# Projecting and masking the first keys ahead of the first tokens in an attention and mixture-of-experts kernel

### What does this kernel compute?

```python
def attention(query, ctx):
    Q = heads(query @ Wq.T + bq); K = heads(ctx @ Wk.T + bk); V = heads(ctx @ Wv.T + bv)
    attn = softmax(einsum('bhqd,bhkd->bhqk', Q, K) * 8 ** -0.5)
    return merge(einsum('bhqk,bhkd->bhqd', attn, V)) @ Wo.T + bo

x = x + attention(layernorm(x), ctx)
t = layernorm(x)
e = argmax(t @ Wr + br)                      # one expert per token
h = gelu(gelu(t @ W1[e] + b1[e]) @ W2[e] + b2[e])
out = x + h @ W3[e] + b3[e]
```

### Which lines change?

The constants and the weights of queries, keys and values are now issued by ScalarE, and the tokens and contexts of the first three loads come first on SyncE. The first pair's keys are projected, copied out and masked (by VectorE) ahead of the tokens, with semaphores of their own. GpSimd builds the selectors `RowOne` in slot -3 and copies the token ids in slot 2; the additions of the output bias for the first four pairs move to slots -1, 0 and 1. The number and place of the `spin` matmuls differ, and some waits move from slot -2 to slot 0. At the end GpSimd no longer waits for the last six stores; SyncE's waits for them stay.

```diff
--- before.py
+++ after.py
@@ -146,7 +146,7 @@
         S = {}
         for name in """idle_set wqk_in small_in wv_in wo_in w_in tok_in lt_ready ones_ready tok_ready const_zero
                 ln_stats ln_rstd xn_ready bias_added xnT_ps xnT_sb kf_ready q_ps q_ready km_ready qm_ready v_ps v_sb
-                s_ps max_done shT_ps shT_sb st_ps exp_done pv_ps ot_sb d_ps on_ready e_ps oT_sb f_ps x2_ready
+                s_ps km_first k_first max_done shT_ps shT_sb st_ps exp_done pv_ps ot_sb d_ps on_ready e_ps oT_sb f_ps x2_ready
                 ln2_stats ln2_rstd x2n_ready x2T_ps x2T_sb lg_ps lg_in onehot_ready rk_ps rk_in pos_ready scattered scattered_late
                 c_ln c_ln2 c_rec c_lg c_at c_tab c_pow c_pow2 base_ready
                 tables pad_in passed
@@ -242,20 +242,17 @@
                 sp.dma_start(ctxs[:, a * P:b * P], ctxT[:, a * P:b * P]).then_inc(S[f"ctx_in{g}"], 16)
 
             tokens_in(0)
-            sp.dma_start(C[:], cst).then_inc(S["small_in"], 16)
-            sp.dma_start(WqkT[:, 1, :], wkT).then_inc(S["wqk_in"], 16)
             context_in(0)
-            sp.dma_start(WqkT[:, 0, :], wqT).then_inc(S["wqk_in"], 16)
-            sp.dma_start(Bqkv[:], bqkv).then_inc(S["wqk_in"], 16)
             tokens_in(1)
-            sp.dma_start(WvT[:], wvT).then_inc(S["wv_in"], 16)
             context_in(1)
+            tokens_in(2)
+            context_in(2)
             sp.dma_start(WoT[:], woT).then_inc(S["wo_in"], 16)
             sp.dma_start(Bo[:], bo).then_inc(S["wo_in"], 16)
             sp.dma_start(Wr[:], wr).then_inc(S["wo_in"], 16)
             sp.dma_start(Br[:], br).then_inc(S["wo_in"], 16)
             sp.dma_start(Tok[:], tok).then_inc(S["tok_in"], 16)
-            for g in range(2, len(LOADS)):
+            for g in range(3, len(LOADS)):
                 tokens_in(g)
                 context_in(g)
             for e in range(NE):
@@ -351,7 +348,10 @@
             def scores(n):
 
                 p = n // 2
-                W(pe, "km_ready", p + 1)
+                if p == 0:
+                    W(pe, "km_first", 1)
+                else:
+                    W(pe, "km_ready", p)
                 W(pe, "q_ready", p + 1)
                 for t in range(NG):
                     if t < 2:
@@ -424,10 +424,14 @@
                 ins.then_inc(S["xnT_ps"], 1)
 
             def keys_queries(p):
-                W(pe, "xnT_sb", p + 1)
                 W(pe, "v_sb", p - 1)
-                W(pe, f"ctx_in{load_of(2 * p)}", 16)
-                mm(psA[:, T:2 * T], WqkT[:, 1, :], ctxs[:, p * T:(p + 1) * T], start=True, stop=True)
+                if p:
+                    W(pe, "xnT_sb", p + 1)
+                    W(pe, f"ctx_in{load_of(2 * p)}", 16)
+                    mm(psA[:, T:2 * T], WqkT[:, 1, :], ctxs[:, p * T:(p + 1) * T], start=True, stop=True)
+                else:
+                    spin(3)
+                    W(pe, "xnT_sb", 1)
                 mm(psA[:, 0:T], WqkT[:, 0, :], xnT[:], start=True, stop=True).then_inc(S["q_ps"], 1)
 
             def values(v):
@@ -473,11 +477,16 @@
                     mm(psT[3][:, 0:P], Idle[:], Idle[:], start=True, stop=True)
 
             pe.wait_ge(S["idle_set"], 1)
-            spin(32)
+            spin(14)
             pe.wait_ge(S["small_in"], 16)
             pe.wait_ge(S["wqk_in"], 48)
+
+            pe.wait_ge(S["ctx_in0"], 16)
+            mm(psA[:, T:2 * T], WqkT[:, 1, :], ctxs[:, 0:T], start=True, stop=True).then_inc(S["k_first"], 1)
+            spin(3)
+            W(pe, "kf_ready", 1)
             for i in range(FIRST, NB):
-                if i == -2:
+                if i == 0:
                     pe.wait_ge(S["wv_in"], 16)
                     pe.wait_ge(S["wo_in"], 64)
                     pe.wait_ge(S["lt_ready"], 1)
@@ -512,8 +521,10 @@
 
                 if p is not None:
                     keys_queries(p)
-                if i == -4:
-                    spin(12)
+                if i in (-4, -2):
+                    spin(4)
+                if i == -1:
+                    spin(8)
                 if i % 2:
                     small(i)
 
@@ -649,17 +660,28 @@
                 p = pair_if(i, -4)
                 if p is not None:
                     W(act, "q_ps", p + 1)
-                    W(act, "km_ready", p - 2)
+                if p is not None and p > 0:
+                    if p == 3:
+                        W(act, "km_first", 1)
+                    W(act, "km_ready", p - 3)
                     A(Kf[:, p % 3, :], psA[:, T:2 * T], ACT.Identity, bias=Bqkv[:, 1:2]).then_inc(S["kf_ready"], 1)
+                if p is not None:
                     W(act, "qm_ready", p - 1)
                     W(act, "s_ps", 8 * (p - 1))
                     A(Qr[:, p % 2, :].bitcast(F32R), psA[:, 0:T], ACT.Identity, bias=Bqkv[:, 0:1])
                     A(Qf[:, p % 2, :], psA[:, 0:T], ACT.Identity, bias=Bqkv[:, 0:1]).then_inc(S["q_ready"], 1)
 
+            act.dma_start(C[:], cst).then_inc(S["small_in"], 16)
+            act.dma_start(WqkT[:, 1, :], wkT).then_inc(S["wqk_in"], 16)
+            act.dma_start(Bqkv[:], bqkv).then_inc(S["wqk_in"], 16)
+            act.dma_start(WqkT[:, 0, :], wqT).then_inc(S["wqk_in"], 16)
+            act.dma_start(WvT[:], wvT).then_inc(S["wv_in"], 16)
             act.wait_ge(S["small_in"], 16)
             nc.scalar.copy(LtOne[:].rearrange("p a b -> p (a b)"), C[:, C_LT:C_LT + 2 * P]).then_inc(S["lt_ready"], 1)
             act.wait_ge(S["wqk_in"], 48)
             act.wait_ge(S["ones_ready"], 2)
+            W(act, "k_first", 1)
+            A(Kf[:, 0, :], psA[:, T:2 * T], ACT.Identity, bias=Bqkv[:, 1:2]).then_inc(S["kf_ready"], 1)
             for i in range(FIRST, NB):
                 if seq(i):
                     exponentials(i, 0)
@@ -992,9 +1014,16 @@
             for i in range(FIRST, NB - 1):
                 if i == -2:
                     dve.wait_ge(S["wo_in"], 64)
-                    dve.wait_ge(S["ones_ready"], 4)
+                    dve.wait_ge(S["ones_ready"], 3)
                     dve.wait_ge(S["base_ready"], 1)
                 slot(i)
+                if i == -4:
+
+                    W(dve, "kf_ready", 1)
+                    for j in range(NJ):
+                        ins = V.tensor_scalar(Km[:, 0, j, :].bitcast(F32R), Kf[:, 0, :],
+                                              C[:, C_MASK + j:C_MASK + j + 1], 0.0, op0=ALU.mult, op1=ALU.add)
+                    ins.then_inc(S["km_first"], 1)
                 if i == NB - 4:
                     first_counts()
                 if i == NB - 3:
@@ -1041,11 +1070,16 @@
             pool.wait_ge(S["const_zero"], 1)
             G_.memset(PadTile[:, 2 * D:ROW].bitcast(I32), TOKENS).then_inc(S["const_zero"], 1)
             pool.wait_ge(S["small_in"], 16)
-            for j in range(NJ):
-                G_.tensor_scalar(RowOne[:, j, :].bitcast(F32R), C[:, C_ONE:C_ONE + P], C[:, C_JROW + j:C_JROW + j + 1], 0.0,
-                                 op0=ALU.mult, op1=ALU.add)
-            pool.wait_ge(S["tok_in"], 16)
-            G_.tensor_copy(Rows[:, :, 2 * D].bitcast(I32), Tok[:]).then_inc(S["ones_ready"], 1)
+
+            def selectors():
+                for j in range(NJ):
+                    ins = G_.tensor_scalar(RowOne[:, j, :].bitcast(F32R), C[:, C_ONE:C_ONE + P],
+                                           C[:, C_JROW + j:C_JROW + j + 1], 0.0, op0=ALU.mult, op1=ALU.add)
+                ins.then_inc(S["ones_ready"], 1)
+
+            def token_ids():
+                pool.wait_ge(S["tok_in"], 16)
+                G_.tensor_copy(Rows[:, :, 2 * D].bitcast(I32), Tok[:]).then_inc(S["tok_ready"], 1)
 
             def factors(g):
                 a, b = LOADS[g]
@@ -1100,6 +1134,8 @@
 
             def scatter(n):
                 W(pool, "pos_ready", n // 4 + 1)
+                if n == 0:
+                    W(pool, "tok_ready", 1)
                 G_.indirect_dma_start(
                     out=scratch, out_offset=bass.IndirectOffsetOnAxis(ap=pos[:, n:n + 1], axis=0),
                     in_=Rows[:, n, :], in_offset=None).then_inc(S["scattered" if n < 4 * QA else "scattered_late"], 16)
@@ -1113,7 +1149,7 @@
                 if rstd_load(i) is not None:
                     factors(rstd_load(i))
                 q, p, km, qm = pair_if(i, 6), pair_if(i, -5), pair_if(i, -3), pair_if(i, -2)
-                if km is not None:
+                if km:
                     key_masks(km)
                 if q is not None:
                     factors2(q)
@@ -1123,8 +1159,13 @@
                     query_masks(qm)
                 if q is not None:
                     normed2(q)
-                if p is not None:
-                    biased(p)
+
+                for b in {-5: [], -3: [], -1: [0], 0: [1], 1: [2, 3]}.get(i, [p] if p is not None else []):
+                    biased(b)
+                if i == -3:
+                    selectors()
+                if i == 2:
+                    token_ids()
```

(2 more changed lines are left out.)

### What does the profiler show before the change?

The page is one execution under the profiler, slowest core; times in us unless marked ns, Lnnn a source line. Parts: engine busy times, 40 slices in busy tenths (PEclk is TensorE's granted clock), DMA queues, the critical chain, the costliest instruction groups (busy, mean ns, idle before and its releaser), DMA issues.

```text
span 336.5 us, 11120 instructions
## 1 busy us (share of the span) xinstructions
PE 314.1 (93%) x3627; PEld 265.9 (79%) x3627; DVE 202.0 (60%) x650; ACT 207.4 (62%) x597; POOL 213.7 (64%) x359
## 2 busy tenths in 40 slices
PE   8769999999999999999998899999999999999980
PEld 8645767777777777777776689998999999999970
DVE  2073777777878888888788665486344443444410
ACT  2126777787676786777865855555656666566630
POOL 5775367766888989989974377856434445344441
PEclk9976999999999999999999999999999999999995
DMA  4999940000000100101011311223212122121100
GB/s 138 279 384 406 381 74 2 2 2 3 3 18 18 37 31 18 36 19 33 31 49 51 96 66 56 81 87 103 65 55 64 48 70 60 56 70 44 51 11 1
DMA packets 19166, 26.07 MB, mean 77 GB/s; under 512 B 3206, under 2 KB 14343, under 8 KB 19121
## 3 DMA queue, kind: packets, MB, share of 16 engines
q1 hardware_dynamic: 16336, 19.04, 18.3%
q0 software_dynamic: 2784, 6.45, 5.4%
HBM read 17.85 MB, written 7.95 MB: 77 GB/s over the span
## 4 chain that ended last, share of the span: by engine, by line
PE 79%; POOL 5%; issue 4%; DVE 3%; DMA 2%; SPq 2%; ACT 2%; POOLq 1%; ACTq 0%; DVEq 0%
PE bank L551 17%; PE bank L311 10%; PE bank L385 9%; PE bank L535 8%; PE bank L368 6%; PE bank L562 4%; PE bank L318 4%; PE bank L334 3%; PE bank L430 3%; PE bank L458 2%; PE bank L437 2%; PE bank L349 2%; PE bank L431 2%; DVE NM L745 2%; POOL scratch L1103 2%
## 5 line engine op out<-in xcount | busy, mean ns | idle before, releaser
L745 DVE TENSOR_REDUCE NM<-bank 128x4 f32<-128x512 f32 x128 | 84.5, 674 | 28.0 <-PE bank L368 27.9
L608 ACT ACTIVATE Ex<-bank 128x512 f32<-128x512 f32 x128 | 70.6, 613 | 33.7 <-PE bank L318 33.7
L551 PE MATMUL bank<-H,W2s 128*128 128x128 f32 x624 | 76.5, 276 | 0.0
L1152 POOL DMA_INDIRECT out<-OUT,G x39 | 39.1, 1004 | 56.5 <-DVE OUT L984 52.3
L551 PEld LDWEIGHTS bank<-H,W2s 128*128 128x128 f32 x624 | 72.7, 192 | 0.0
L968 DVE COPY Ws<-WAll 128x774 f32 x39 | 22.9, 587 | 62.9 <-PE bank L562 59.3
L703 ACT ACTIVATE H<-bank,Ws 128x128 f32<-128x128 f32 x78 | 28.7, 367 | 48.0 <-PE bank L551 48.0
L694 ACT ACTIVATE H<-bank,Ws 128x128 f32<-128x128 f32 x156 | 44.5, 368 | 4.9 <-PE bank L535 2.4
L535 PE MATMUL bank<-GT,Ws 128*128 128x128 f32 x312 | 41.6, 276 | 1.6 <-ACT GT L685 1.0
L1103 POOL DMA_INDIRECT scratch<-Rows,pos x32 | 33.7, 1053 | 11.5 <-DVE pos L829 6.2
L311 PE MATMUL bank<-Qm,Kf 32*128 32x512 f32 x256 | 39.1, 669 | 0.9 <-DVE NM L745 0.9
(11 more groups left out here) (115 smaller groups left out, 502.7 us busy)
## 6 DMA issues: line engine op xcount, KB each, us to landing
G<-scratch SPq DMA_DIRECT2D x39, 128.5 KB, 2.1
W2All<-in_w SPq DMA_DIRECT2D x8, 512.0 KB, 11.0
WAll<-in_wa SPq DMA_DIRECT2D x8, 387.0 KB, 10.4
Rows<-in_x SPq DMA_DIRECT2D x7, 256.0 KB, 5.7
ctxs<-in_ctxT SPq DMA_DIRECT2D x7, 256.0 KB, 5.9
scratch<-PadTile SPq DMA_DIRECT2D x9, 128.5 KB, 11.2
out<-OUT,G POOLq DMA_INDIRECT x39, 2.4
B<-in_b SPq DMA_DIRECT2D x1, 512.0 KB, 14.1
```

The source lines that it names most:

```text
L551: ins = mm(ps2[h][:, 0:P], W2s[:, u, f * D2 + h * P:f * D2 + (h + 1) * P], H1[:, u, f, :], start=(f == 0), stop=(f == 3))
L608: A(Ex[:, n % 2, t * 512:(t + 1) * 512], psT[t][:, :], ACT.Exp, scale=SCALE).then_inc(S["exp_done"], 1)
L745: V.tensor_reduce(NM[:, n % 2, 32 * t:32 * t + NJ], (psT[0], psT[1], psS[0], psS[1])[t][:, :].rearrange("p (a b) -> p a b", b=P), axis=AX. ...
L1152: G_.indirect_dma_start(out=out, out_offset=bass.IndirectOffsetOnAxis(ap=G[:, c % NG6, 2 * D:ROW].bitcast(I32), axis=0), in_=OUT[:, c % NU ...
```

### How long did it take before?

| | before |
|---|---|
| median of three runs | 339.47 us (337.6 to 339.6) |
| profiled execution, its own time | 338.25 us |
| its span in the trace | 336.5 us |
| mean granted TensorE clock | 0.973 |
| busy: TensorE matmul, VectorE, ScalarE, GpSimd | 93%, 60%, 62%, 64% |
| share of the chain that ended last: TensorE, GpSimd, issue | 79%, 5%, 4% |

### What was expected?

The prediction took TensorE to bound the kernel once attention runs and GpSimd to bound the start. From 339.5 us it took 7.4 (7.2 for the first scores, 0.2 for the end), giving 332.0 us, between 328.8 and 335.3.

### Faster or slower?

Faster: a run takes 2.8% less time than it did.

| | before | after |
|---|---|---|
| median | 338.8 us (337.6 to 339.6) | 328.51 us (328.34 to 331.09) |
| span of the profiled execution | 336.5 us | 326.9 us |
| mean granted TensorE clock | 0.973 | 0.991 |
| first scores start (PE, out of Km and Qr) | 16.84 us | 11.23 us |
| first weighted sums start (PE, out of Ex and Vst) | 33.95 us | 25.19 us |

The ratio of times is 0.9718, with a 95% interval of 0.9673 to 0.9764: about 2.8% faster. In the two traces the 9.60 us of the span come from four stretches: the first scores start 5.61 us earlier; from them to the first weighted sums it takes 13.96 us instead of 17.11, 3.15 less; from there to the last result 293.51 instead of 292.99, 0.52 more; and the end is 1.36 shorter.

The account below looks back on a forecast made before the run.

Parts of the forecast that it names:

- GpSimd stood in the way at the start: First pair's normalization waits on GpSimd behind the token ids (landing 8.88 us), the second's behind key masks (1.83 us); both waits go.
- The size of the head start: Start up to the first scores: they start at about 9.7 us instead of 16.91, 7.2 us earlier.
- the way from the power to the queries: First pair's start: stays at 4.5 us, the query copy taking the key copy's place, so queries at about 9.2 us.
- The half microsecond kept for the fillers of the ramp: Between first queries and first scores: half a microsecond allowed for fillers, so scores start at about 9.7 us.
- The clock: Low TensorE clock early on (0.50 from 24 to 28 us): same loss as before, 3 us to either side.
- The end: End of the program, where one engine fewer waits: a gain of 0.2 us.
- What the head start was worth at the end: Steady part, bound by TensorE: a head start travels to the end if later loads and GpSimd's work move up too.
- The feared other side: Early low clock over twice as many iterations, masks delaying VectorE's maxima: lead lost, end near 341 us; slower given 0.04.

### Why was the prediction right about the way and too small in the sum?

The change made the kernel faster by 10.3 us, 338.8 to 328.5 (ratio 0.9718, interval 0.9673 to 0.9764), for two main causes and a smaller one: attention's first scores start 5.61 us earlier, TensorE no longer loses 3.15 us to a half-rate clock right after them, and the end of the program is 1.36 us shorter. Between these, 0.52 us were given back; the sum is the 9.60 us by which the span shrank. The prediction was 332.0 us with 328.8 as its low end; the measured 328.5 lies 0.3 below it. It counted a gain of 7.4 us from a start of 339.5. That this came so near is partly luck: it has 1.6 us too much for the start, and 3.15 and 1.16 too little for the clock and the end.

**GpSimd stood in the way at the start: right.** The prediction held that the first pair's normalization waits behind the token ids (their load is the fourteenth on the queue, not the thirteenth), and the second pair's behind the key masks. With only GpSimd's new order and 14 opening fillers (matmuls without meaning) in place of 32, the power with which the normalization begins starts at 5.32 instead of 9.12 us and the first scores at 13.04 instead of 16.84: 3.80 us. Both edits have a part in it, as the 32 fillers of the kernel before ended only at 10.07 us. There the key masks still hold GpSimd for 1.83 us. With the keys ahead and masked by VectorE, in the whole change, the first scores come 1.81 us earlier still, at 11.23, which makes the 5.61.

**The size of the head start: too large, 7.2 us against 5.61.** The prediction had the first scores at about 9.7 us; they start 1.53 later, by two terms. It put the power at about 4.7 us, since the constants would come sooner by their own queue; it starts at 5.57. The constants land at about 4.1 us and before at about 4.0 (issued at 0.77 with 3.3 us to landing, before at 1.28 with 2.7), and the first tokens, issued at 0.77 in both, take 3.6 us instead of 2.3, so that VectorE has the variance at 5.41 and not at 5.17. With all loads put back on one queue the power starts at 5.39 and the kernel takes 328.48 us, the same.

The other term is the way from the power to the queries, put at 4.5 us: it took 5.24. The matmul of the keys is gone from it. But TensorE comes late from its opening fillers, and takes up the normalized pair 1.02 us after it is ready, at 8.34 instead of 7.32 (0.14 us in the kernel before); and the scores wait for a second copy of the queries, which ends at 10.81, 0.37 after the first, and which the prediction left out. With 10 instead of 14 opening fillers the first scores start at 10.37 us and the kernel takes 327.81. The half microsecond kept for the fillers of the ramp was about what lies between that copy and the scores, 0.42 us, but it is the second pair's transposes: with those fillers taken out, the transposes wait for the same copy.

**The clock: the term that failed.** The prediction counted the low-clock stretch as costing what it did before, with 3 us to either side. It went away: from 20 to 32 us the granted clock was 1.00, the 2.4 GHz level, instead of mostly 0.50, the 1.2 GHz level, and the way from the first scores to the first weighted sums took 13.96 us instead of 17.11. In the traces of the two kernels and of six variants this way follows the clock: 13.55 to 13.96 us in the five where it stayed at 1.00, 17.11 to 17.32 in the three where it fell. What keeps the clock was tried from both sides. With the fillers of the ramp taken out of the new kernel, TensorE was busy for 2.58 of the 4 us from 8 to 12, where the new kernel has 3.93; the clock stood at 0.50 from 12 to 24 us, and the time was 331.91, 3.4 more, although the first scores came earlier. With fillers alone put into the gaps of the old kernel, the profiled execution kept the clock and took 335.97 us, but the median was 338.26, no gain, and its executions went up to 340.25 at a mean clock of 0.977. So in the new kernel the fillers are needed, and in the old start they were not enough; what else decides there was not settled. The Trainium skill, "TensorE: Matmul & The Clock Gate", Part 1, "What's actually happening", says that a gate sets the clock by how busy the array has lately been and that activity releases it; the ramp without fillers agrees, with its 2.58 of 4 us ahead of the fall. The rise came late in the old kernel: from 24 to 32 us TensorE was busy for 3.91 and 3.99 of each 4 us before it, at a clock of 0.50 and 0.53.

**The end: right in sign, 0.2 us against 1.36.** The prediction thought of one waiter fewer. With GpSimd's six waits put back the last result stood 9.58 us before the end of the span instead of 8.20, and the kernel took 329.91 us, 1.40 more, a part of which may be its slightly lower clock. With the waits, GpSimd's own end work of 5.88 us starts behind the landing of the last store; without them it starts beside it.

**What the head start was worth at the end: right.** The lead of 8.76 us at the first weighted sums is still 8.24 at the last result: with TensorE busy for 118.06 of the 120 us from 60 to 180, a lead at the start travels to the end. Where the 0.52 us went was not followed.

The feared other side, a low clock that lasts over more iterations and eats the lead, did not come; but GpSimd's new order alone, with fewer opening fillers, shows it in part. Its clock stood at 0.50 from 20 to 32 us and beyond, and of its 3.80 us at the first scores the median kept 2.97 (335.52 us, beside 338.49 for the kernel before on the same chip).

### What carries over to other kernels?

Where one engine bounds the steady part, look at the first microseconds: take out of each engine's program all that its first dependent does not need yet, then ask which engine is next in line, since here the opening fillers of TensorE took GpSimd's place at once. Price TensorE's clock as a term of its own whenever the density of a ramp changes: it was a third of this gain, and without the fillers of the ramp it was lost. At the end of a program, let an engine whose waits another one repeats run out early.

### What did the runs show of the hardware that was not expected?

The granted clock of the windows reads 1.00 from the first microsecond on, but the opening fillers do not run at that rate. Of the same filler, in windows of the kernel before (first) and after (second), over that line alone (from:to, length, PE busy and count, PEld busy and count, clock, DMA share, GB/s):

```profile
3.00:5.00 2.00, 2.00 (x14) 2.00 (x14) 1.00 0.72 212
5.00:7.00 2.00, 2.00 (x20) 2.00 (x19) 1.00 0.68 200
```

```profile
3.00:5.00 2.00, 2.00 (x11) 2.00 (x11) 1.00 1.09 330
5.00:7.00 2.00, 2.00 (x12) 2.00 (x10) 1.00 1.04 328
```

Before, 20 ran in the 2 us from 5 to 7; after, 12 (those cut by an edge are counted), and 28 of them took 6.16 us, 0.22 each, while eight in the ramp took 0.89, 0.11 each. In the traces of the four other kernels that open with the same 28, these took 5.12 to 6.02 us. So the same number of opening fillers may end early or late, and here the late end was on the path: differences of up to a microsecond between the first scores of two such traces can be this alone. When the rate rises, and why, no run here shows. A count of matmuls in a window tells the rate where the clock's column does not.

Executions of one and the same program differ in their mean clock, and in time with it: the old kernel with more fillers took from 335.97 us at 0.991 to 340.25 us at 0.977, 4.3 us apart.
